# A graph layer with a part of its layernorm coefficients moved from GpSimd to VectorE, gathers moved between stages, and two orders changed

### What does this kernel compute?

```python
h = jnp.maximum(_layernorm(x), 0.0)                       # 50000 nodes x 128
deg = segment_sum(ones, src); dis = where(deg > 0, deg ** -0.5, 0)
w = where(src == dst, 0, dis[src] * edge_weight * dis[dst])
agg = segment_sum(w[:, None] * h[dst], src)               # 50000 edges
x = x + agg + (dis * dis)[:, None] * h
h = jnp.maximum(_layernorm(x), 0.0)
filt = silu(edge_attr_50 @ We1 + be1) @ We2 + be2         # 50000 x 50
agg = segment_sum(h[src] * filt, dst)
out = x + h + silu(agg @ Wn1 + bn1) @ Wn2 + bn2
```

### What was edited?

- In six of the ten batches (1, 2, 4, 5, 7, 8) GpSimd computes the variance only; VectorE takes the inverse root, the scale and the shift, two groups before they are used.
- Of the degree factors the first 120 of 391 columns are computed before the node stage, the others by VectorE at its start.
- Of the 152 x gathers 40 instead of 69 are issued beside the count, eight or twelve instead of seven between two batches, and four instead of eight in edge layer 1, all in its first group.
- In edge layer 1 TensorE's look-up for group g + 1 stands between the two halves of group g, instead of the look-up for g + 2 behind group g. ScalarE norms the x rows of group 2 after the sums of group 1 instead of before them.
- ScalarE's loop over the Sign activations of the count, and VectorE's loop in the node stage, are written out.

```diff
+ON_VECTOR = (1, 2, 4, 5, 7, 8)
...
-X_EARLY, X_LATE, X_BATCH = 67, 2, 7
-X_MORE = (4, 4)
+X_EARLY, X_BATCH, X_BATCH_MORE = 40, 8, 4
+X_MORE = (4, 0)
...
+FIRST_DEGREES = RING * K
...
+        def degrees(cols, some, room):
+
+
+            d, root = d_all[:, cols], r_all[:, cols]
+            nc.vector.tensor_scalar(some, d, 1.0, None, ALU.min)
+            steps.link(nc.vector.tensor_scalar(d, d, 1.0, None, ALU.max))
+            rsqrt(nc.vector, steps, root, d, room)
+            nc.vector.tensor_tensor(s_all[:, cols], d, root, ALU.mult)
+            steps.link(nc.vector.tensor_tensor(dis_all[:, cols], some, root, ALU.mult))
...
+            layernorm_variance(e, steps, n, k, eps_d, st, small)
+            rsqrt(e, steps, scale[0:n, 0:k], small[0:n, 2, 0:k], small[0:n, 3, 0:k])
...
+        def layernorm_variance(e, steps, n, k, eps_d, st, small):
...
-                if stage != "shift":
+                if stage in ("both", "scale"):
                     e.wait_ge(self.stats_ready, g + many)
                     layernorm_scale(e, steps, n, k, eps_d, self.st[:, at, :], self.small[:, slot], scale)
-                if stage != "scale":
+                if stage == "variance":
+                    e.wait_ge(self.stats_ready, g + many)
+                    layernorm_variance(e, steps, n, k, eps_d, self.st[:, at, :], self.small[:, slot])
+                    e.sem_inc(self.variance_ready, 1)
+                if stage == "finish":
+                    e.wait_ge(self.variance_ready, [t * BATCH for t in ON_VECTOR].index(g) + 1)
+                    rsqrt(e, steps, scale[0:n], self.small[0:n, slot, 2, 0:k], self.small[0:n, slot, 3, 0:k])
+                if stage in ("both", "shift", "finish"):
+                    if e is nc.gpsimd and g:
+                        pool_steps.eng.wait_ge(self.coef_ready, g)
                     layernorm_shift(e, steps, n, k, dis, self.small[:, slot], scale, shift
                                     ).then_inc(self.coef_ready, many)
...
-                at, batches = X_EARLY + X_LATE, 2
+                at, batches = X_EARLY, 1
                 for g in range(0, NG, BATCH):
                     many, b = min(BATCH, NG - g), g % RING
                     pool.wait_ge(x_rows_asked, batches)
-                    self.coefficients(nc.gpsimd, pool_steps, g, b, b // BATCH, many, K, P, "both" if g else "shift")
+                    if g == FIRST_DEGREES // K:
+                        pool.wait_ge(degrees_set, 1)
+                    on_vector = g // BATCH in ON_VECTOR
+                    self.coefficients(nc.gpsimd, pool_steps, g, b, b // BATCH, many, K, P,
+                                      "variance" if on_vector else "both" if g else "shift")
                     if g + BATCH < NG:
-                        batches += fetch_x_rows(pool, at, X_BATCH)
-                        at += X_BATCH
+                        rows_now = X_BATCH + X_BATCH_MORE * on_vector
+                        batches += fetch_x_rows(pool, at, rows_now)
+                        at += rows_now
...
-                fetch_x_rows(pool, X_EARLY, X_LATE)
...
-                steps.link(nc.vector.scalar_tensor_tensor(out=r[:, :], in0=q[:, :], scalar=0.5, in1=deg[:, 0:T + 1],
+                steps.link(nc.vector.scalar_tensor_tensor(out=d_all[:, :], in0=q[:, :], scalar=0.5, in1=deg[:, 0:T + 1],
                                                           op0=ALU.mult, op1=ALU.add))
-                nc.vector.tensor_scalar(t1[:, :], r[:, :], 1.0, None, ALU.min)
-                steps.link(nc.vector.tensor_scalar(d_all[:, :], r[:, :], 1.0, None, ALU.max))
-                rsqrt(nc.vector, steps, r_all[:, :], d_all[:, :], q[:, :])
-                nc.vector.tensor_tensor(s_all[:, :], d_all[:, :], r_all[:, :], ALU.mult)
-                steps.link(nc.vector.tensor_tensor(dis_all[:, :], t1[:, :], r_all[:, :], ALU.mult))
+                degrees(slice(0, FIRST_DEGREES), t1[:, 0:FIRST_DEGREES], q[:, 0:FIRST_DEGREES])
...
-                with act.Fori(0, NG // 3) as i:
-                    for b in range(3):
-                        g = i * 3 + b
-                        act.wait_ge(r_ready, g + 1)
-                        for m in range(ACT_K):
-                            at = K - ACT_K + m
-                            last = nc.scalar.activation(side_r[:, b, m, :], edges_r[:, :], ACT.Sign,
-                                                        scale=-1.0, bias=r_now[:, b, at:at + 1])
-                        last.then_inc(sides_ready, 1)
+                for g in range(NG):
+                    b = g % 3
+                    act.wait_ge(r_ready, g + 1)
+                    for m in range(ACT_K):
+                        at = K - ACT_K + m
+                        last = nc.scalar.activation(side_r[:, b, m, :], edges_r[:, :], ACT.Sign,
+                                                    scale=-1.0, bias=r_now[:, b, at:at + 1])
+                    last.then_inc(sides_ready, 1)
...
+                many, scratch = T + 1 - FIRST_DEGREES, gt[:, OUT_RING - 1, :, :].rearrange("p k d -> p (k d)")
+                degrees(slice(FIRST_DEGREES, T + 1), scratch[:, 0:many], scratch[:, many:2 * many])
+                dve.sem_inc(degrees_set, 1)
...
-                node_groups(dve, group)
+                steps.eng = dve
+                for g in range(NG + 1):
+                    group(g, g // RING, g % RING, *size(g))
+                    first = g + 2
+                    if first // BATCH in ON_VECTOR and first % BATCH == 0:
+                        nodes_1.coefficients(nc.vector, steps, first, first % RING, first % RING // BATCH,
+                                             min(BATCH, NG - first), K, P, "finish")
...
                     slot, cols = b % OUT_RING, bass.ds(g * K, tiles)
+                    if slot == OUT_RING - 1:
+                        act.wait_ge(degrees_set, 1)
...
+                        if isinstance(g, int) and g < 2:
+                            x_norm(g + 1, 1 - b)
                         if isinstance(g, int) and g == 0:
-                            x_norm(1, 1)
+                            return
                         if with_x(g + 2):
                             x_norm(g + 2, b)
...
                                     last = nc.tensor.matmul(to, same[0:n, b, k, at:at + n], got[0:n, b, unit[later], :],
                                                             start=(later == m), stop=(later == len(unit) - 1))
                             last.then_inc(summed, 1)
-                        if isinstance(g, int) and g < 2:
-                            look_up(g + 1)
-                        if isinstance(g, int) and g == 0:
-                            return
-                        if with_x(g + 2):
-                            look_up(g + 2)
+                            if with_x(g + 1) and k == (UNITS - 1 if isinstance(g, int) and g == 0 else 0):
+                                look_up(g + 1)
```

More of the change, by code:

```diff
@@ L137, in rsqrt @@
                     steps.link(e.tensor_tensor(y, y, t, ALU.mult))
+        def degrees(cols, some, room):
[5 more added lines that the diff above has]
+            steps.link(nc.vector.tensor_tensor(dis_all[:, cols], some, root, ALU.mult))
         def layernorm_scale(e, steps, n, k, eps_d, st, small, scale):
-            total, diff, var, room = (small[0:n, m, 0:k] for m in range(4))
+            layernorm_variance(e, steps, n, k, eps_d, st, small)
+            rsqrt(e, steps, scale[0:n, 0:k], small[0:n, 2, 0:k], small[0:n, 3, 0:k])
+        def layernorm_variance(e, steps, n, k, eps_d, st, small):
+            total, diff, var = (small[0:n, m, 0:k] for m in range(3))
             even, odd = st[0:n, 0:k, 0:3], st[0:n, 0:k, 3:6]
@@ L157, in layernorm_scale @@
                 steps.link(e.tensor_tensor(var, var, diff, ALU.add), scalar=True)
-            rsqrt(e, steps, scale[0:n, 0:k], var, room)
         def layernorm_shift(e, steps, n, k, dis, small, scale, shift):
@@ L209, in __init__ @@
                 self.stats_ready, self.coef_ready = flag("stats_ready"), flag("coef_ready")
+                self.variance_ready = flag("variance_ready")
             def load(self, sp, g, i, b, tiles, n):
@@ L270, in build @@
         x_rows_in, x_rows_asked, x_more_in = sem("x_rows_in"), sem("x_rows_asked"), sem("x_more_in")
+        degrees_set = sem("degrees_set")
         def x_tile(h, m):
```

### What does the profiler show before the change?

One profiled execution on the slowest core, in us unless ns is written; L12 is line 12 of the kernel. 1 busy time (PEld: TensorE's weight loads), 2 busy tenths in 40 slices (PEclk: granted clock), 3 DMA queues, 4 the chain that ended last, 5 costly groups with the idle time before them and its releaser, 6 DMA issues. The chain is left out here.

```text
span 2886.5 us, 35365 instructions
## 1 busy us (share of the span) xinstructions
PE 1381.7 (48%) x6912; PEld 1072.9 (37%) x6912; DVE 1769.2 (61%) x7260; ACT 959.3 (33%) x2284; POOL 2290.0 (79%) x2035
## 2 busy tenths in 40 slices
PE   6400134455544555555345544554455445544298
PEld 4300133344433444444333333333333333323298
DVE  8899757667667676676365545554555455545165
ACT  7687501111110111111034433443343334333165
POOL 8677678888888888888768888888888888887597
PEclk9855567766777776667667777777777777777699
DMA  4199745555555555555455555555555555555599
GB/s 159 47 406 414 246 78 99 91 102 99 87 102 99 90 99 89 103 99 87 69 122 121 114 107 104 126 110 106 105 127 108 106 104 127 108 106 107 143 414 394
DMA packets 251632, 398.77 MB, mean 138 GB/s; under 512 B 39004, under 2 KB 174106, under 8 KB 251576
## 3 DMA queue, kind: packets, MB, share of 16 engines
q1 hardware_dynamic: 113976, 294.00, 28.8%
q0 software_dynamic: 137600, 104.17, 28.5%
HBM read 216.81 MB, written 170.72 MB: 134 GB/s over the span
## 5 line engine op out<-in xcount | busy, mean ns | idle before, releaser
L1102 POOL DMA_INDIRECT m_table<-sums,sums_at x391 | 626.3, 1602 | 145.0 <-issue 116.2
L713 POOL DMA_INDIRECT z_table<-sums,sums_at x391 | 633.1, 1619 | 134.0 <-issue 128.3
L907 PE MATMUL head_p<-got,same 128*128 128x128 f32 x2186 | 351.5, 335 | 453.6 <-DMA got<-g_table,gather_at 453.6
L1325 PE MATMUL part_sums<-u_room,message 128*128 128x128 f32 (+4 forms) x782 | 269.9, 495 | 568.8 <-DVE message L1188 568.7
L907 PEld LDWEIGHTS head_p<-got,same 128*128 128x128 f32 x2186 | 345.3, 250 | 478.3 <-DMA got<-g_table,gather_at 285.0
L1081 POOL DMA_INDIRECT u_room<-z_table,gather_at x391 | 386.5, 988 | 120.6 <-issue 115.3
L1325 PEld LDWEIGHTS part_sums<-u_room,message 128*128 128x128 f32 (+1 forms) x782 | 170.1, 231 | 717.2 <-issue 639.9
L921 PE MATMUL dis_p<-dis_all,x_hot 128*128 128x391 f32 x304 | 191.6, 805 | 305.8 <-DVE x_hot L805 305.8
L1236 ACT ACTIVATE u_room<-u_room,coef 128x128 f32<-128x128 f32 x391 | 154.7, 480 | 541.1 <-DVE coef L165 541.1
L690 POOL DMA_INDIRECT got<-g_table,gather_at x239 | 253.9, 1062 | 72.9 <-issue 69.2
L752 DVE SCALAR_TENSOR_TENSOR junk<-spread,key,before 128x128 bf16<-128x128 int32 (+4 forms) x391 | 237.1, 606 | 0.1
(11 more groups left out here) (173 smaller groups left out, 3153.2 us busy)
## 6 DMA issues: line engine op xcount, KB each, us to landing
z_table<-zt SPq DMA_DIRECT2D x39, 660.0 KB, 9.9
zr<-z_table SPq DMA_DIRECT2D x39, 660.0 KB, 7.5
rows_n<-in_x SPq DMA_DIRECT2D x39, 640.0 KB, 11.4
g_table<-gt SPq DMA_DIRECT2D x39, 640.0 KB, 9.9
spread<-in_src_by_tile SPq DMA_DIRECT2D x78, 320.0 KB, 3.8
m_table<-zeros SPq DMA_DIRECT2D x78, 320.0 KB, 4.3
mn<-m_table SPq DMA_DIRECT2D x39, 640.0 KB, 12.0
out<-u_room SPq DMA_DIRECT2D x39, 640.0 KB, 13.2
```

The lines of the kernel that those rows point to most:

```text
L713: pool.indirect_dma_start(z_table[:, :], bass.IndirectOffsetOnAxis(sums_at[0:n, b, j:j + 1], axis=0), sums[0:n, b, j, :], None, compute_op ...
L907: last = nc.tensor.matmul(to, same[0:n, b, k, at:at + n], got[0:n, b, unit[later], :], start=(later == m), stop=(later == len(unit) - 1))
L1102: pool.indirect_dma_start(m_table[:, :], bass.IndirectOffsetOnAxis(sums_at[0:n, b, j:j + 1], axis=0), sums[0:n, b, j, :], None, compute_op ...
L1325: last = nc.tensor.matmul(part_sums[:, 0:cols], message[0:n, (b + k) % 2, later, :], same[0:n, b, at:at + cols], start=(later == len(part) ...
```

### How fast was the old version?

| what | value |
|---|---|
| time, median of 3 runs | 2885.31 us (2885.12 to 2885.84) |
| the profiled execution | 2888.19 us, span 2886.5 us |
| busy over the span | PE 1381.7, DVE 1769.2, ACT 959.3, POOL 2290.0 us |
| stages, by their first instructions | count up to 134.8 us, node stage up to 335 us, then edge layer 1 |
| DVE busy in 160-200, 200-240, 240-280, 280-320 | 39.12, 37.58, 36.16, 32.27 us |
| ACT busy in the same | 33.88, 31.34, 31.47, 38.82 us |
| share of the DMA engines in the same | 1.02, 1.02, 1.02, 0.95 |
| one x gather on POOL (L279), x152 | 1166 ns busy |
| z_table adds on POOL (L713), x391 | 633.1 us busy, 1619 ns each |

### Did it help?

New time over old: 0.9942, so faster.

| | before | after |
|---|---|---|
| time, median of 5 runs | 2885.31 us (2883.12 to 2887.49) | 2870.22 us (2865.7 to 2871.8) |
| ratio | | 0.9942 (0.9932 to 0.9953) |
| profiled execution | 2888.19 us, span 2886.5 us | 2865.7 us, span 2864.0 us |

The kernel is 15 to 17 us faster. Of the two profiled executions the one before is slower and the one after as fast as any timed run of its kernel, so that they stand 22.5 us apart; a sum of the traces comes out 6 to 7 us too large.

A forecast was written before the change was run, and what follows sets the result against it. Limits taken: ScalarE in the count, full DMA and busy VectorE side by side in the node stage, GpSimd in edge layer 1. Terms -10 + 8 - 16 = -18 us gave 2867 us, range 2855 to 2879 us.

The forecast's parts named there:

- The largest term: First groups of edge layer 1: late x gathers and GpSimd's stand both go, 11.0 + 5.0 = 16 us saved.
- Count and degrees: Before the node stage: about twelve table loads go, 6 us back; fewer degree columns ahead, 4 us; stage starts 10 us earlier.
- Node stage: Node stage: 33 more gathers on full DMA, roots and degrees on busy VectorE, limits side by side: 8 us longer.
- Start of edge layer 1: First groups of edge layer 1: GpSimd's 11.0 us stand and four x gathers of 5.0 us go, -16 us.
- Steady state of edge layer 1: Later groups of edge layer 1: the later look-up still ends before VectorE needs it, so nothing changes.
- the way in which the kernel would have become slower: Node stage: extra work doesn't overlap, ScalarE waits for coefficients, 20 + 8 + 15 us; about 2902 us, slower 0.04.

### Why was the prediction right?

Forecast were 2867 us and faster; measured were 2870.22 us and a ratio of 0.9942. The sum held, and in part by luck. In the traces the node stage cost 7 us more than forecast, the count gave 3 us more, and the steady part of edge layer 1, for which nothing was forecast, gave 6. These errors nearly cancel. The largest term had the right size and a reason that is only half of the cause.

**The main cause of the gain is the order of work in edge layer 1.** With nothing but the two orders changed in the kernel before (TensorE's look-up between the halves of a group, ScalarE's norm after the sums), the ratio was 0.9951 (0.9937 to 0.9965); with everything changed but edge layer 1, it was 0.9994 (0.9984 to 1.0004). So the orders alone give 14 of the 17 us, by the ratios, and count and node stage together 1.7. Those 1.7 us are a gain and a loss: with the Sign loop alone put back the changed kernel lost 6 us by the medians and 11 by the ratios, so what was moved into and within the node stage costs the kernel between 4 and 9 us. No run had the orders and the written-out loop without these moves.

**Count and degrees: forecast -10 us, measured -12.7.** The step was that ScalarE, without a gap, is the limit of the count, and that its table loads would go with the loop. They did: one load instead of thirteen, 1.3 us instead of 16.7. VectorE then became the limit, with 40.00 of 40 us busy. With the loop alone put back the node stage started at 131.82 us instead of 122.32, so the loop is 9.5 us of it, where 6 were forecast. That kernel had forty gathers beside the count instead of 69 and part of the degrees moved, and its node stage still started only 3.2 us earlier than before: the degrees more than account for that, and fewer gathers beside the count gave nothing. (The Trainium skill, "ScalarE activation tables: per-element evaluation and per-set limits", section "Table sets in the compiler and the runtime", says that the back end places the table loads per block; the thirteen loads of a loop with thirteen turns agree with it.) The degrees gave 4.1 us, as forecast: the stretch from VectorE's first read of the sums to the node stage went from 10.6 to 6.5 us.

**Node stage: forecast +8 us, measured +15.1.** This term was mis-sized, because it left out an engine. The forecast took the larger of two limits, full DMA and busy VectorE, side by side. GpSimd, which had 33 more gathers to issue there, was not in it. These are GpSimd's gathers from the start of the stage to its last one, before and after:

```profile
L279 POOL DMA_INDIRECT x_rows<-in_x,dst_i x75 | 79.5, 1060 | 23.0 <-issue 22.8
...
L310 POOL DMA_INDIRECT x_rows<-in_x,dst_i x108 | 112.1, 1038 | 36.3 <-issue 30.8 <-POOL small_n L173 5.3
```

With the idle time before them they take 102.5 us before and 148.4 after, 46 more. All else that GpSimd does in the stage, the coefficients above all, takes 91 us before and 58 after, 33 less. So its own work became 12.5 us longer, 193.7 and then 206.2 us, and it stood for VectorE's statistics only 4.2 and 3.4 us in it. In both traces it is also the last to finish. The last write that SyncE issues (SPq, the queue of the plain transfers), GpSimd's last gather and its first transfer of the next stage, before:

```profile
325.49 0.77 SPq L520 DMA_DIRECT2D z_table<-zt  x1
...
327.75 0.96 POOL L279 DMA_INDIRECT x_rows<-in_x,dst_i  x1 [0.30 <-issue]
335.75 0.62 POOL L683 DMA_DIRECT2D m_table<-zeros  x1 [7.03 <-DVE gather_at L727]
```

and after:

```profile
323.78 0.88 SPq L545 DMA_DIRECT2D z_table<-zt  x1
...
327.55 0.95 POOL L310 DMA_INDIRECT x_rows<-in_x,dst_i  x1 [0.30 <-issue]
338.22 0.62 POOL L719 DMA_DIRECT2D m_table<-zeros  x1 [9.72 <-DVE gather_at L763]
```

From the end of that gather to the first transfer of the next stage it is 7.0 us in all three kernels with the old node stage and 9.7 us in all four with the new one and 108 gathers, while SyncE's last write lies 8.2 to 9.5 and 13.6 to 14.8 us ahead of it. So the stage ends with GpSimd, and 12.5 us of its work and 2.7 us of a longer pause make the 15.1. Why the pause is longer stays open. Two other runs agree. With four gathers fewer in the stage, in the kernel that had edge layer 1 as before, GpSimd's last gather ended 203.0 us after the start and the stage was 3.5 us shorter. In the one execution in which the gathers took 23 us more, the stage was 16 us longer. This is read from the traces; no run moved the gathers alone.

The other two limits did grow, but they end sooner. The DMA summaries of the two stages, from the start of the stage to its end, first before:

```profile
DMA packets 17819, 74.75 MB, mean 374 GB/s; under 512 B 2928, under 2 KB 3168, under 8 KB 17808
```

then after:

```profile
DMA packets 18877, 76.93 MB, mean 356 GB/s; under 512 B 3456, under 2 KB 3696, under 8 KB 18864
```

The 2.18 MB more take 5.3 us at 413 GB/s. In the rest of the 15.1 us the DMA engines did not run full: measured against 413 GB/s, the stage lost 8.0 us up to 160 us before and 12.0 after, and 12.1 and 16.9 us from 290 us on. VectorE is not the limit either: with 54 of its added operations left out, 11 us of work, the kernel took 2868.76 us, 1.5 less. With all degrees computed ahead of the stage, 6 us less for VectorE in it, the stage still lasted 216.3 us, and GpSimd's work in it 206.6.

**Start of edge layer 1: forecast -16 us, measured -16.3 with a different set of causes.** The step said that GpSimd stood idle for 11.0 us because VectorE waited for late x rows and ScalarE normed group 2 ahead of the sums of group 1. Both were true in the trace, but the forecast overlooked the third: TensorE's look-up for group 2 stood behind both halves of group 1. With only the four late gathers moved to the count the kernel did not get faster at all (1.0001); the stand came back one group later, 11.36 us, and VectorE waited 15.71 us for the look-up. With only the orders changed 6.5 us of stand were left. Up to its 36th scatter (GpSimd's add of one tile of sums to the table in HBM) the layer gained 5.6 us with the gathers alone, 6.0 with the orders alone and 16.8 with both: some 5 us come only when both are there. TensorE's order and ScalarE's were not tried apart. The trace of the kernel before could not show the look-up as a cause, since the rows came even later and hid it.

**Steady state of edge layer 1: forecast nothing, measured about 7 us.** This step was wrong. The look-up order is the only thing that differs there. Counted in the timelines from 440 to 1390 us, from the first scatter of one half to the first of the next, a half takes 13.745 us before, 13.728 with the four gathers moved and 13.724 with layer 1 as before, but 13.646 after and 13.631 with the orders alone: 0.1 us in each of some 70 halves. The other three kernels with the new order have 13.61 to 13.66 us. The argument was that GpSimd is the limit and that the later look-up still ends before VectorE needs it. The second half of it does not hold. VectorE's first operation behind the look-up, from 440 to 1390 us before:

```profile
L817 DVE SCALAR_TENSOR_TENSOR x_dis_terms<-iota_r,x_r,dis_p 128x391 bf16<-128x391 f16 x140 | 78.7, 620 | 53.4 <-PE dis_p L921 53.4
```

and after:

```profile
L853 DVE SCALAR_TENSOR_TENSOR x_dis_terms<-iota_r,x_r,dis_p 128x391 bf16<-128x391 f16 x137 | 77.0, 619 | 222.6 <-PE dis_p L955 222.6
```

VectorE waits 222.6 us for the look-up, where it was 53.4, and that costs nothing, since GpSimd still does not wait for it: its idle time adds up to about 170 us in both. What changed is how long GpSimd's own issues take. In the timeline before one of them looks like this, with VectorE beside it:

```profile
707.84 0.67 DVE L749 TENSOR_SCALAR same<-spread,key,weight 128x640 f32<-128x640 int32 x1
708.43 0.87 DVE L752 SCALAR_TENSOR_TENSOR junk<-spread,key,before 128x640 bf16<-128x640 int32 x1
708.53 2.20 POOL L713 DMA_INDIRECT z_table<-sums,sums_at  x1 [0.30 <-issue]
```

The scatter takes 2.20 us where the shortest take 1.55. Of 554 issues before 94 are more than 0.15 us over the shortest of their kind, and 93 of these overlap with VectorE's compares (the `same` and `junk` operations above); of 557 after there are 87, all beside compares, and with the orders alone 81 of 559, all beside compares. None of the 135 to 140 issues beside an idle VectorE was long. All excess together is 49.3 us before, 43.9 after and 42.7 with the orders alone, which is most of the 7 us. The new order moves the compares against GpSimd's issues, and fewer of them collide. That the collisions cause the long issues is read from what coincides; no run took the compares away. The Trainium skill, "SBUF — State Buffer", section "Who interferes with whom", tells of a port pair that VectorE and GpSimd share: where a VectorE instruction runs in a mode that uses both of its pairs, one of the two engines holds the shared pair for a whole instruction and the other is blocked. The overlap agrees with that; whether the compares ran in such a mode, and which of the two held the pair, no run here shows.

The range, 2855 to 2879 us, held with room, and the way in which the kernel would have become slower did not come: ScalarE waited 8.6 us in all for VectorE's coefficients in the node stage, not 15 on top of 28.

### What carries over to other kernels?

When a stand at the start of a pipeline ends last on one wait, look behind it for the next that it hides, and ask what each is worth alone; here the late gathers alone gave back their own 5 us in the layer and nothing of the stand. An order that costs an idle engine nothing can still pay where its neighbour's operations collide with the limiting engine's issues, so compare the durations of the limit's own instructions, not only its waits. And when work is moved into a full stage, count it for every engine that handles it, the one that issues the transfers too. The 33 gathers moved here were priced by their bytes, at 8 us; GpSimd needed 46 us for them and was relieved of 33. What came out ahead of the stage hardly belonged to the moved work: of the 12.7 us, 9.5 were the written-out loop and the rest the degrees, and 15.1 us were lost in the stage.

### What did the runs show of the hardware?

- A GpSimd engine that issues indirect transfers slows down when VectorE has no gaps. In the count an x gather took 1349 ns on average before and 1693 ns after, when VectorE was busy for 40.00 of 40 us; with the Sign loop kept, and VectorE busy for 37.20 of 40 us, the same forty took 1367 ns.
- In one execution every second x gather took 3.0 us over a stretch of some 40 us, and the kernel 10 to 15 us more than in its other runs.
- With the DMA engines' share at 1.02 the node stage moved 411 to 412 GB/s with 108 gathers in it and 413 to 414 with 75.
- From the end of GpSimd's last gather to the first transfer of the next stage it was 7.0 us in three kernels and 9.7 us in four others whose VectorE loop in the stage was written out.
